# VectorE's order in a recurrence step, and SiLU and maxima two slots on in some FFN tiles

## The edit

In the recurrence, DVE's difference of the second half is issued ahead of the first half's state. In the FFN, SiLU, absolute value and maximum of the groups b = 0 to 5 move two slots on, in tiles 0 and 1 of the first FFN and in all tiles of the second; groups 6 and 7 stay. The slot in which a W2 piece is quantized is two after its clip, where it was one.

```diff
-    PUT2_SLOT = {u: CLIP2_SLOT[u] + 1 for u in range(32)}
+    PUT2_SLOT = {u: CLIP2_SLOT[u] + 2 for u in range(32)}
...
+    def off(ph, j, b):
+        return 2 if (ph == 2 or j < 2) and b < 6 else 0
...
-                if k >= 5 and k % 4 == 1 and j < nt:
-                    silu(j, (k - 5) // 4)
-                if k >= 6 and k % 4 == 2 and j < nt:
-                    absolute(j, (k - 6) // 4)
+                for b in range(7):
+                    if j < nt and k == 4 * b + 5 + off(ph, j, b):
+                        silu(j, b)
+                    if j < nt and k == 4 * b + 6 + off(ph, j, b):
+                        absolute(j, b)
...
-                if k >= 11 and k % 4 == 3 and j < nt:
-                    take_max(j, (k - 7) // 4)
+                for b in range(1, 7):
+                    if j < nt and k == 4 * b + 7 + off(ph, j, b):
+                        take_max(j, b)
...
     def cfc_dve():
         for s in range(NSTEP):
-            if s >= CW + 2:
-                dve.wait_ge(hc_done, s - CW - 1)
-            for half in range(2):
-                n = 2 * s + half
-                f1, f2, tt = gateF[half][:, 0], gateF[half][:, 1], gateT[half][:]
+            f1 = [gateF[half][:, 0] for half in range(2)]
+            f2 = [gateF[half][:, 1] for half in range(2)]
+
+            def difference(half):
+                dve.wait_ge(gate_done, 4 * s + 2 * half + 1)
+                dve.tensor_tensor(mixd[half][:], f2[half], f1[half], ALU.subtract).then_inc(mix_d, 1)
+
+            def weigh(half):
+                dve.wait_ge(gate_done, 4 * s + 2 * half + 2)
+                dve.wait_ge(mix_d, 2 * s + half + 1)
+                dve.scalar_tensor_tensor(mixu[half][:], gateT[half][:], 1.0, mixd[half][:], ALU.add, ALU.mult).then_inc(mix_u, 1)
+
+            def state(half):
                 hh = hcur[s % 2][:, 2 * half:2 * half + 2, :]
-                dve.wait_ge(gate_done, 4 * s + 2 * half + 1)
-                dve.tensor_tensor(mixd[half][:], f2, f1, ALU.subtract).then_inc(mix_d, 1)
-                dve.wait_ge(gate_done, 4 * s + 2 * half + 2)
-                dve.wait_ge(mix_d, n + 1)
-                dve.scalar_tensor_tensor(mixu[half][:], tt, 1.0, mixd[half][:], ALU.add, ALU.mult).then_inc(mix_u, 1)
-                dve.wait_ge(mix_u, n + 1)
+                dve.wait_ge(mix_u, 2 * s + half + 1)
                 if s == CW:
-                    dve.scalar_tensor_tensor(hh, mixu[half][:], 0.5, f1, ALU.mult, ALU.add).then_inc(mix_h, 1)
+                    dve.scalar_tensor_tensor(hh, mixu[half][:], 0.5, f1[half], ALU.mult, ALU.add).then_inc(mix_h, 1)
                     dve.wait_ge(mix_h, half + 1)
                     dve.tensor_scalar(hh[:, :, 0:1], hh[:, :, 0:1], pcs[:, 4:5], None, ALU.mult).then_inc(h_done, 1)
                 else:
-                    dve.scalar_tensor_tensor(hh, mixu[half][:], 0.5, f1, ALU.mult, ALU.add).then_inc(h_done, 1)
+                    dve.scalar_tensor_tensor(hh, mixu[half][:], 0.5, f1[half], ALU.mult, ALU.add).then_inc(h_done, 1)
+
+            if s >= CW + 2:
+                dve.wait_ge(hc_done, s - CW - 1)
+            difference(0)
+            weigh(0)
+            difference(1)
+            state(0)
+            weigh(1)
+            state(1)
             if 8 <= s < 15:
                 bias_dve(s - 8)
```

## The computation

```python
# x: (4, 4096, 1024)
def ffn(x):                       # w1: 1024 -> 4096, w2: 4096 -> 1024, ternary weights
    h = bit_linear(x, w1)         # x quantized to int8 per row, w = clip(round(w/mean|w|), -1, 1)
    h = depthwise_conv1d(h)       # 3 taps along the sequence, per channel
    h = silu(h)
    return bit_linear(h, w2)      # h quantized per row: needs max |h| over its 4096 channels

def step(h, xt):                  # the recurrence (CfC), H = 512
    cat = concatenate([xt, h])
    ff1 = tanh(cat @ ff1_w.T + ff1_b)
    ff2 = tanh(cat @ ff2_w.T + ff2_b)
    t_i = sigmoid((cat @ ta_w.T + ta_b) * 0.1 + (cat @ tb_w.T + tb_b))
    return ff1 * (1 - t_i) + t_i * ff2

x = x + 0.5 * ffn(layernorm(x))
x = x + attn(layernorm(x))        # layernorm, linear state space, CfC scan, output projection, + residual
x = x + 0.5 * ffn(layernorm(x))
```

## Where the time went without the edit

| | us |
|---|---|
| median of 3 runs | 1488.51 (1486.38 to 1489.43) |
| profiled execution, its own time | 1487.43 |
| its span, slowest core | 1485.9 |
| PE / DVE / ACT / POOL busy in the span | 1213.9 / 1078.9 / 899.1 / 663.1 |

### One profiled run, no edit

One profiled execution on the slowest core, in us unless ns is written; L12 is line 12 of the kernel. 1 busy time (PEld: TensorE's weight loads), 2 busy tenths in 40 slices (PEclk: granted clock), 3 DMA queues, 4 the chain that ended last, 5 costly groups with the idle time before them and its releaser, 6 DMA issues.

```text
span 1485.9 us, 31843 instructions; the slowest of 8 cores (1479.3 to 1485.9 us)
## 1 busy us (share of the span) xinstructions
PE 1213.9 (82%) x10357; PEld 827.8 (56%) x10370; DVE 1078.9 (73%) x2123; ACT 899.1 (61%) x1334; POOL 663.1 (45%) x658
## 2 busy tenths in 40 slices
PE   1145554999999999999588883866999999998998
PEld 0033432666666666664377772644666666665643
DVE  4688888888888888783556555687787887877741
ACT  1577766777787777763233332566676766765641
POOL 1210252477677775576400443127354364633531
PEclk9995755999999999999799996998999999999999
DMA  8946364322212211216030002012021221110011
GB/s 269 313 143 227 114 199 127 65 58 77 67 44 58 65 65 44 44 59 156 32 85 3 3 3 85 15 43 72 28 74 58 86 72 44 58 58 24 35 58 57
DMA packets 40682, 118.35 MB, mean 80 GB/s; under 512 B 4388, under 2 KB 12740, under 8 KB 40520
## 3 DMA queue, kind: packets, MB, share of 16 engines
q1 hardware_dynamic: 29144, 107.10, 21.0%
q0 software_dynamic: 11376, 9.22, 4.0%
HBM read 97.17 MB, written 25.70 MB: 83 GB/s over the span
## 4 chain that ended last, share of the span: by engine, by line
PE 21%; DVE 11%; issue 9%; ACT 6%; POOL 2%; DVEq 1%; ACTq 0%; POOLq 0%
PE bank L812 9%; PE bank L792 8%; ACT y L961 2%; DVE mixu L1567 2%; DVE mixd L1564 2%; PE bank L1539 2%; DVE y L1125 2%; DVE M L1066 1%; ACT gateF L1550 1%; PE bank L765 1%; POOL y L1352 1%; DVE y L1183 1%; DVE hcur L1574 1%; ACT q L920 1%; ACT ab L910 1%
## 5 line engine op out<-in xcount | busy, mean ns | idle before, releaser
L792 PE MATMUL bank<-xqT,w1q 128*128 128x258 bf16 (+1 forms) x4352 | 590.0, 283 | 101.9 <-DVE y L1125 84.6
L792 PEld LDWEIGHTS bank<-xqT,w1q 128*128 128x128 fp8e4 x4352 | 427.6, 102 | 267.4 <-issue 128.8
L812 PE MATMUL bank<-w2q,q 128*128 128x512 fp8e4 x2112 | 527.3, 380 | 0.0
L1352 POOL TENSOR_TENSOR y<-y,Rb 128x1024 f32<-128x1024 f32 (+1 forms) x136 | 339.4, 2520 | 202.1 <-ACT Rb L997 202.1
L961 ACT ACTIVATE y<-bank,convbs,convws 128x256 f32<-128x256 f32 (+1 forms) x544 | 295.0, 551 | 146.9 <-PE bank L792 144.1
L1183 DVE SCALAR_TENSOR_TENSOR y<-bank,convws,y 128x256 f32<-128x256 f32 (+1 forms) x544 | 256.2, 471 | 175.9 <-ACT y L961 174.4
L812 PEld LDWEIGHTS bank<-w2q,q 128*128 128x128 f16 x2112 | 204.2, 97 | 161.7 <-issue 1.9
L1125 DVE SCALAR_TENSOR_TENSOR y<-bank,convws,y 128x256 f32<-128x256 f32 (+1 forms) x544 | 253.9, 467 | 0.0
L898 ACT ACTIVATE y<-y 128x1024 f32<-128x1024 f32 (+1 forms) x136 | 140.0, 1030 | 120.6 <-DVE y L1125 119.3
L1066 DVE TENSOR_TENSOR M<-M,ab 128x1024 f32<-128x1024 f32 (+1 forms) x119 | 197.3, 1658 | 1.9 <-ACT ab L910 1.9
L920 ACT ACTIVATE q<-y 128x1024 f16<-128x1024 f32 (+1 forms) x136 | 138.8, 1022 | 22.5 <-POOL y L1352 14.3
(11 more groups left out here) (188 smaller groups left out, 1195.4 us busy)
## 6 DMA issues: line engine op xcount, KB each, us to landing
w2r<-w2T SPq DMA_DIRECT2D x28, 1024.0 KB, 6.2
w1r<-w1T SPq DMA_DIRECT2D x7, 2048.0 KB, 24.3
x1t<-xall SPq DMA_DIRECT2D x19, 512.0 KB, 3.7
basebuf<-x1t SPq DMA_DIRECT2D x17, 512.0 KB, 2.9
xg<-xall SPq DMA_DIRECT2D x16, 512.0 KB, 5.2
x1t<-x2buf SPq DMA_DIRECT2D x16, 512.0 KB, 4.1
out<-x1t SPq DMA_DIRECT2D x16, 512.0 KB, 2.6
xg<-basebuf SPq DMA_DIRECT2D x14, 512.0 KB, 4.3
```

The source lines that it names most:

```text
L792: mm = pe.matmul(a_bank(n)[:, 0:tw + 2], w1q[:, c, k * P:(k + 1) * P], xqT[j % 3][:, c, 0:tw + 2], start=c == 0, stop=c == DC - 1)
L812: mm = pe.matmul(pB[e % 2][:], q[:, qs, kh, :], w2q[:, kh, 512 * h:512 * h + 512], start=kh == 0, stop=kh == HC - 1)
L1352: pool.tensor_tensor(v, v, Rb[:, 0:w].unsqueeze(1).to_broadcast([P, 4, w]), ALU.mult).then_inc(scaled_done, 1)
```

## Forecast, written ahead of the run

Bounds: a closed chain in the recurrence, VectorE and ScalarE holding each other up in the first FFN, TensorE in the second. 1488.5 - 12.5 - 6 - 2 = 1468 us, 8 times in 10 between 1459 and 1478.

## Timing with the edit

New time over old: 0.9679, so faster.

The changed kernel takes 1440.68 us, median of 4 runs, against 1488.27 us for the kernel before, also 4 runs: faster by 47.6 us. One of the four runs of the changed kernel took 1518.74 us, with the four cores of one die at a granted clock of 0.88 where the others had 0.94; it is in that median (without it, 1439.84 us) but not in the ratio, which is 0.9679, 95% interval 0.966 to 0.9698. The profiled execution took 1439.67 us.

A forecast was written before the change was run, and what follows sets the result against it.

The forecast's parts named there:

- The recurrence, counted 12.5 us: Recurrence: VectorE's new order makes each step 0.3 us shorter, 12 to 13 us over 40 steps, all on the chain.
- The first FFN, counted 6 us: First FFN's tiles without outputs: two slots of distance take out a fifth to a third of VectorE's idle time, 6 us.
- The second FFN, counted 2 us: Second FFN: TensorE is the bound, and maxima sharing slots with long VectorE work give some back; 2 us gained.
- The rival that this FFN gains from how it is entered: Second FFN: part of its gain comes from entry after a shorter recurrence, at a higher clock; no chance given.
- The way to the other side: FFNs: late W2 reloads stall VectorE's clips, stacked maxima stall second FFN's products; 8 and 10 us lost, 1494 us; slower 0.03.

## Afterwards

### Why the prediction was wrong

The forecast was 1468 us with a range of 1459 to 1478; 1440.68 us was measured. The direction was right, the size was not: 20.5 us were counted, 47.6 came. The main cause of the measured gain lies in the FFN tiles whose work was moved: 32.6 of the 47.8 us of span went there (12.8 in tiles 0 and 1 of the first FFN, 19.8 in the second FFN), and 15.6 in the stretch with the recurrence, where VectorE's new order makes each of 40 steps 0.35 us shorter. That split is shown by the tile starts of both traces. What works in the FFN tiles is, by the waits, that ACT and DVE, both in program order, stand less for each other: in the second FFN's tile 0 ACT's wait before SiLU fell from 9.9 to 1.3 us and DVE's wait for ACT's tap from 12.1 to 8.2 us. In one tile, the seventh of the second FFN, most of the 5.6 us has another cause, a maximum held up by GpSimd. Which of the moved instructions carried which part inside the FFNs was not isolated by a run.

**The recurrence, counted 12.5 us: right.** The forecast moved VectorE's difference of the second half ahead of the first half's state, and from that put the second half's state 0.33 us earlier and the step 0.3 us shorter. The step went from 3.63 to 3.28 us, 0.35 us, over 40 steps 14 us; from the first difference of the first step to that of the last it fell from 147.7 to 134.0 us in the median of the cores (149.5 to 133.8 on the two slowest). The forecast said that the first 18 matmuls, started later, would end just as the second state lets the other 30 go. They do: all 48 now run in one piece.

**The first FFN, counted 6 us: mechanism right, term too small by half.** The forecast said that ACT and DVE hold each other up, and took a fifth to a third of the 28.9 us for which DVE stood before its first tap between 100 and 330 us. That stretch is not tiles 0 and 1: they run from 86 to 265 us, and there DVE stood 21.6 us. This fell to 10.0 us, by 11.6, more than half of it, and the two tiles became 12.8 us shorter. In tile 1 the part that mattered was most likely not the SiLU that the forecast named beside the clips, but the one-line change of the slot in which W2 is quantized. ACT waited 0.0 us before SiLU in that tile and 27.3 us before quantizing; this fell to 17.6 us, DVE's wait for ACT's tap fell from 14.0 to 4.5 us, and the tile fell by 9.2 us. The forecast looked at this slot only as a danger to the staging buffers; the 28 loads of W2 from HBM did take longer from issue to landing (6.9 us against 6.2 in the median), but DVE still stood 0.0 us before its clips. The mutual wait is not split by a run: with the quantizing moved alone, ACT might have come to wait at SiLU instead. Tile 0, which quantizes no W2, became 3.6 us shorter. There ACT's wait before SiLU went from 3.7 to 1.1 us, and its wait before quantizing W1, which was not moved, from 9.2 to 5.9 us. PE stood about as long as before (30.7 and 30.1 us in the median of the cores); what it lost there is busy time, at a granted clock of 0.77 where it was 0.71.

**The second FFN, counted 2 us, measured 19.8: this is the step that failed.** "In the second FFN TensorE is the bound" was read from 1060 to 1420 us. That holds for four of the eight tiles, 2 to 5, and they gave 2.7 us (4.4 in the median of the cores), although ACT's waits before SiLU fell there from 32.0 to 3.7 us: PE had stood only 2.8 us in these 254. The reading was then carried over to the whole FFN, and three things were left out.

1. Tiles 0 and 1 lie ahead of 1060 us. There PE was busy 38.7 of 51 and 41.9 of 62 us before, so it was not the bound. They gave 4.3 and 4.5 us. In tile 0 ACT's wait before SiLU fell from 9.9 to 1.3 us while the maxima took 1.22 us each in both kernels, so no faster maximum pays there; what is left is the spacing between the engines.
2. PE's idle time was counted only before the first product. In tile 0 PE stood another 6.3 us before the output projection, for an addition that comes behind the same taps in DVE's order. After a long stall PE also ran at the lower of its two levels: at a granted clock of 0.50 behind the 3.83 us stall in tile 0 and behind the 4.97 us one in tile 6. For tile 1 the two kernels by stretch (the columns are PE's, its weight loads', DVE's, ACT's and POOL's busy us with instructions, granted clock, DMA share, GB/s), before and after:

```profile
983.00:1045.00 62.00, 41.93 (x284) 29.92 (x284) 48.69 (x95) 42.20 (x63) 31.07 (x26) 0.83 0.15 52
```

```profile
950.00:1008.00 58.00, 37.88 (x287) 27.70 (x288) 46.34 (x97) 42.58 (x63) 31.85 (x26) 0.94 0.16 55
```

   The granted clock rose from 0.83 to 0.94 and PE's busy time fell by 4.1 us for the same matmuls, while its idle time stayed at 20.1 us; its waits for DVE before the first product even rose (7.6 to 9.3 us). Over tiles 0 and 1, in the median of the cores, PE's idle time fell by about 3 us of the 8.4 that went, and the rest was its own busy time at a higher granted clock. How much of that clock is only a consequence of fewer long stalls was not isolated. The rival that this FFN gains from how it is entered explains little: its first four slots went from 4.2 to about 3.9 us in the median of the cores, 0.3 or 0.4 of tile 0's 5.5 us.
3. PE's longest single stall in this FFN was not due to SiLU. In tile 6 one maximum took 7.07 us instead of 1.22, from 1345.23 to 1352.30; GpSimd's three scalings, back to back, ran from 1344.27 to 1351.22. The maximum ended 1.08 us after they did: read so, it was held up until they were through, and then took about its own 1.2 us. DVE did no tap for 7 us, and PE stood 4.97 us. With the maxima two slots on, the one that meets these scalings starts 2.51 us before their end and takes 3.59 us, and PE stands 1.46 us. The difference of the two stalls, 3.5 us, and the slower matmuls behind the first (granted clock 0.95 in the tile before, 1.00 after) make up most of the 5.6 us that the tile became shorter. The forecast expected the moved maxima to meet other long VectorE work and give some of the gain back; in the whole kernel the 119 maxima took 197.3 us before and 188.3 us after.

The Trainium skill, "SBUF — State Buffer", section "Who interferes with whom", says that a VectorE operation with two SBUF inputs contends with a GpSimd operation that reads SBUF, that the port pair they share is an exclusive lock, and that the order of issue decides who blocks. The contention is borne out: the two maxima in tile 6 end 1.08 us behind the scalings' end in both traces (1352.30 against 1351.22, 1313.28 against 1312.20). That the order of issue decides does not fit the 7.07 us maximum: two of the three scalings that it stood for started after it, at 1346.58 and 1348.89 us, and there the measurement decides.

The way to the other side that the forecast named, late reloads and stacked maxima for 1494 us, did not come about: DVE stood 0.0 us before its clips, and of the tiles with moved work only one became longer on any core, tile 2 of the second FFN, 63.4 to 63.8 us on the slowest cores and up to 64.7 us on two others; on the other five it became shorter.

### What to carry to other kernels

When a change acts on all tiles of a stage, cut the stage into its tiles first and read the first and the last ones by themselves: here the four in the middle were bound by TensorE and gave 1.1 us each in the median of the cores, while the other four gave 4.2 us each on average. Where two engines in program order feed each other, a wait that one of them puts ahead of the work for the other can cost both. Try a slot or two of distance for the consumer where no third engine is the bound, and sum all waits of that third engine, not only those before its largest group. An operation that shows one duration many times and several times that once is worth a look at what the other engines ran just then.

### What was not expected of the hardware

A VectorE maximum of two fp32 tiles of 128x1024 in SBUF, 1.22 us by itself, took 7.07 us beside three GpSimd multiplications issued back to back. Beside four in a row, earlier in the same tile, it got in after the first and took 2.96 us (timeline before):

```profile
1318.35 10.29 POOL L1352 TENSOR_TENSOR y<-y,Rb 128x1024 f32<-128x1024 f32 x4 [18.02 <-ACT Rb L997]
1318.82 2.96 DVE L1066 TENSOR_TENSOR M<-M,ab 128x1024 f32<-128x1024 f32 x1
```

Getting in after the first is the rule in these traces. On the slowest core before, 47 maxima started while a multiplication ran, and 46 of them ended 1.08 to 1.18 us behind the end of that one (0.55 us in the narrower last tile of the first FFN). GpSimd pays in turn: the multiplication that such a maximum got ahead of at 1320.66 us took 3.34 us, the others of that row 2.35. The maximum at 1345.23 us is the one exception, and it stands on all 8 cores; after the change one maximum, the one at 1309.69, was passed over in the same way. Why is open.

A stall of TensorE has a second price: behind the 3.83 us stall in tile 0 of the second FFN four matmuls took 1.86 us at a granted clock of 0.50, and after the change, behind a stall of 1.57 us, the same four took 1.02 us at 1.00.
